# Where the found weights of a group are added in layer 0 of a graph network

**Profile.** One profiled execution on the slowest core, in us unless ns is written; L12 is line 12 of the kernel. 1 busy time (PEld: TensorE's weight loads), 2 busy tenths in 40 slices (PEclk: granted clock), 3 DMA queues, 4 the chain that ended last, 5 costly groups with the idle time before them and its releaser, 6 DMA issues.

```text
span 2409.5 us, 41670 instructions
## 1 busy us (share of the span) xinstructions
PE 1875.5 (78%) x6754; PEld 1228.8 (51%) x6755; DVE 1334.3 (55%) x4858; ACT 237.9 (10%) x480; POOL 1396.2 (58%) x1511
## 2 busy tenths in 40 slices
PE   3479967777787788868889996788999947778764
PEld 2245544333444445535667663456775625567543
DVE  6683363454555556614456673345566615467776
ACT  2003200000011111100001111000111200000000
POOL 4300047665554546267777774777777567777772
PEclk9589969688888989967899998789999969898888
DMA  5002243233333333445556554455654454455332
GB/s 155 0 1 96 96 140 102 85 105 110 108 104 101 117 101 118 119 155 161 169 182 230 158 154 127 152 171 175 221 189 149 132 195 152 150 177 192 112 118 58
DMA packets 143833, 321.47 MB, mean 133 GB/s; under 512 B 55401, under 2 KB 66779, under 8 KB 143378
## 3 DMA queue, kind: packets, MB, share of 16 engines
q0 software_dynamic: 65664, 179.39, 26.1%
q10 hardware_dynamic: 67046, 128.78, 14.8%
q1 hardware_dynamic: 10972, 11.51, 1.6%
HBM read 253.64 MB, written 65.94 MB: 133 GB/s over the span
## 4 chain that ended last, share of the span: by engine, by line
PE 46%; issue 14%; DVE 14%; POOL 10%; DMA 7%; DVEq 5%; POOLq 1%; ACT 1%; ACTq 0%; SPq 0%
PE acc L670 21%; PE hp L598 11%; POOL space L452 9%; DMA space<-h_rows,idx_now 7%; PE acc L659 3%; PE pw L696 3%; PE pw L634 3%; DVEq L264 2%; PE rowb L679 2%; PE acc L619 2%; DVE S L1389 2%; DVE S L1285 1%; DVE small L1234 1%; DVE S L1402 1%; DVE small L1238 1%
## 5 line engine op out<-in xcount | busy, mean ns | idle before, releaser
L452 POOL DMA_INDIRECT space<-h_rows,idx_now x1368 | 1330.3, 972 | 612.2 <-issue 390.9
L670 PE MATMUL acc<-space,S 128*128 x3432 | 953.8, 425 | 193.1 <-SPq L340 154.6
L670 PEld LDWEIGHTS acc<-space,S 128*128 128x128 f32 x3432 | 674.0, 209 | 418.8 <-issue 321.0
L1402 DVE TENSOR_SCALAR S<-iota,ecol 128x128 f32<-128x128 f32 x1224 | 378.2, 366 | 520.3 <-PE acc L670 409.5
L598 PE MATMUL hp<-held,XT 128*128 128x512 f32 (+1 forms) x800 | 372.5, 609 | 4.7 <-ACT XT L789 4.7
L1389 DVE SCALAR_TENSOR_TENSOR S<-iota,ecol,rowb 128x128 f32<-128x128 f32 x492 | 153.7, 347 | 180.8 <-PE acc L670 164.3
L598 PEld LDWEIGHTS hp<-held,XT 128*128 128x128 f32 x800 | 154.4, 197 | 161.7 <-issue 154.6
L428 POOL COPY idx_now<-idx 128x20 int32 x76 | 19.6, 258 | 298.1 <-DMA h_rows<-hst 297.8
L659 PE MATMUL acc<-held,XT 128*128 128x256 f32 (+1 forms) x388 | 127.5, 460 | 53.9 <-issue 53.9
L800 ACT ACTIVATE hst<-hp 128x512 f32<-128x512 f32 x200 | 119.4, 597 | 482.9 <-PE hp L598 477.6
L659 PEld LDWEIGHTS acc<-held,XT 128*128 128x128 f32 x388 | 83.3, 226 | 101.6 <-issue 92.3
(11 more groups left out here) (329 smaller groups left out, 1330.4 us busy)
## 6 DMA issues: line engine op xcount, KB each, us to landing
h_rows<-hst ACTq DMA_DIRECT2D x100, 512.0 KB, 3.2
space<-h_rows,idx_now POOLq DMA_INDIRECT x1368, 2.8
space<-h_rows ACTq DMA_DIRECT2D x39, 512.0 KB, 4.3
space<-adj_rows ACTq DMA_DIRECT2D x75, 256.0 KB, 4.8
inv_rows<-h_rows ACTq DMA_DIRECT2D x36, 512.0 KB
adj_rows<-space ACTq DMA_DIRECT2D x8, 800.0 KB
x_rows<-X ACTq DMA_DIRECT2D x1, 3200.0 KB, 10.2
held<-x_rows ACTq DMA_DIRECT2D x1, 3200.0 KB, 13.1
```

What stands on the lines that cost most here:

```text
L452: pool.indirect_dma_start(ring[:, k, :], None, h_gather, bass.IndirectOffsetOnAxis(ap=idx_now[:, k:k + 1], axis=0)).then_inc(landed[k], 16)
L670: nc.tensor.matmul(accs[t % 2][:, 0:D], S[:, at * J + j, :], ring[:, bass.ds((c + j) % SLOTS, 1), :].rearrange("p a d -> p (a d)"), start= ...
L1402: v.tensor_scalar(S[:, at * J + j, :], iota[:, t * P:(t + 1) * P], dst_c[:, bass.ds(c + j, 1)], inv_c[:, bass.ds(c + j, 1)], ALU.is_equal, ...
```

**Starting point.**

| what | value |
|---|---|
| time, median of 3 runs | 2408.72 us (2405.29 to 2410.63) |
| the profiled execution | 2411.19 us, span 2409.5 us |
| busy: PE, DVE, POOL, ACT | 1875.5, 1334.3, 1396.2, 237.9 us |
| layer 0's visits (350 to 1012 us): PE, DVE, POOL busy | 509.46, 350.58, 363.74 us |
| granted PE clock in that stretch | 0.87 |
| selections of layer 0, L1389 | 492, 347 ns each |
| the add of found weights, L1395 | 123, 166 ns each; idle ahead of them 35.9 us |
| rowb products, L679 | 123, 422 ns each |

**Reference program.**

```python
cnt = cnt.at[dst, edge_type].add(1.0)
inv_deg = 1.0 / jnp.maximum(cnt[dst, edge_type], 1.0)
for l in range(DEPTH):                       # DEPTH = 4
    h = jnp.einsum('ni,rio->rno', X, W)
    msg = h[etype, src] * inv_deg[:, None]
    agg = jax.ops.segment_sum(msg, dst, num_segments=X.shape[0])
    out = agg + X @ root + bias
    out = (out - mu) * rsqrt(var + EPS) * gamma + beta
    X = elu(out) + X
```

**Modification.** The add of `found` to `inv_c` becomes a function of its own. In a tile's loop and in its last group it is done for the group before, behind the second of the four selections; for a tile's last group it is done at the end of that group, as before. A tile's first group has no add in it.

```diff
+            def add_found(c, w):
+
+                dve.wait_ge(s["S_ready"], w + (J + 1))
+                dve.wait_ge(s["inv_add"], w + (J + 1))
+                dve.sem_inc(s["passed"], 1)
+                v.tensor_tensor(inv_c[:, bass.ds(c, J)], inv_c[:, bass.ds(c, J)], found[:, bass.ds(w % (2 * J), J)], ALU.add).then_inc(s["inv_add"], J)
+
-            def find(t, c, w, at, back):
+            def find(t, c, w, at, back, earlier=None):
...
-                dve.wait_ge(s["S_ready"], w + (J + 1))
-                dve.wait_ge(s["inv_add"], w + (J + 1))
-                dve.sem_inc(s["passed"], 1)
-                v.tensor_tensor(inv_c[:, bass.ds(c, J)], inv_c[:, bass.ds(c, J)], found[:, bass.ds(w % (2 * J), J)], ALU.add).then_inc(s["inv_add"], J)
+                    if j == 1 and earlier:
+                        add_found(*earlier)
...
                 with dve.Fori(lo_t + J, last_t, J) as c:
-                    find(t, c, w_t + c, 1 - t % 2, 1)
+                    find(t, c, w_t + c, 1 - t % 2, 1, (c - J, w_t + c - J))
                 if t + 1 < NT:
                     selector(t + 1)
-                find(t, last_t, w_t + last_t, t % 2, 0)
+                find(t, last_t, w_t + last_t, t % 2, 0, (last_t - J, w_t + last_t - J))
+                add_found(last_t, w_t + last_t)
```

**After the run.** New time over old: 1.0073, so slower.

The changed kernel takes 2429.01 us (median of 6 runs, 2425.34 to 2432.8) against 2409.68 us for the kernel before (6 runs, the three of the table above among them): a ratio of 1.0073, 95% interval 1.0053 to 1.0092. It is slower by about 18 us.

The account below looks back on a forecast made before the run. PE and DVE waiting for one another in layer 0's loop set its length, so whatever delays the fourth selection lengthens it. Sum: 2408.7 + 8.5 (turns) + 2 (last groups) - 1 (selector) = 2418 us, between 2409 and 2427 in 8 of 10 cases.

Parts of the forecast that it names:

- That the add was off the path before and comes onto it: Layer 0's loop: the add began 0.63 us after the fourth selection, outside the ring; its new place is ahead of the fourth.
- the ring of waits: Layer 0's loop: DVE's selections wait for PE's matmuls to release buffers, PE's product for the fourth selection, 71.2 us in all.
- The slack of 0.11 us: Before a turn's fourth selection, which comes 0.40 us after the third while the others follow every 0.29 to 0.30 us.
- The cost of the add in its new place, 0.12 us for each of 71 turns: Layer 0's loop: each turn grows by 0.05 to 0.19 us, taken as 0.12, which gives 8.5 us.
- The last groups, 2 us: The add in the middle of a tile's last group: about 24 at roughly 0.08 us reach PE, 2 us more.
- The number of turns, 71: Layer 0's loop: 71 of 123 products of weight rows waited for DVE, and each of these turns would grow.
- The selector's earlier start, 1 us back: Ahead of a tile's last group the selector may start earlier by the add and its wait; 1 us counted back.
- The way to a faster kernel, by the 35.9 us in which the add had waited: Tile ends: this wait held them up; some 0.3 us for each of 25 tiles return, 2401 us; chance of over 0.2% faster 0.10.

**Why the prediction was right in its direction and wrong in its size.**

The forecast was 2418 us, between 2409 and 2427, where the kernel before had taken 2408.7. The changed kernel takes 2429.01 us: slower, as forecast, but by 18 us where the terms of the forecast come to 9.5.

The main cause: in layer 0's loop, PE and DVE wait for one another once a turn. DVE builds four selections (`S`), and PE waits for the fourth before it makes `rowb`, the weights for the next four. The change put an add, with its waits and address work, between the second and the third selection, ahead of the fourth. The second and third selections moved from 0.29 to 0.71 us apart; 0.11 us of that was slack, and each turn grew by 0.30 us (3.25 to 3.55). With the same add behind the fourth selection the kernel took 2408.1 us against 2409.0 before, a ratio of 0.9995 (0.9973 to 1.0016), where the change as made has 1.0073 (1.0053 to 1.0092).

**That the add was off the path before and comes onto it: right.** The prediction said so from the ring of waits. Taking it away from the end of a group brought nothing: with the add postponed but behind the fourth selection, it starts 0.45 us behind that selection instead of 0.63, and the kernel takes the same time.

**The slack of 0.11 us: right.** The fourth selection stood 0.40 us behind the third where 0.29 would do. After the change it follows at 0.28 us, and a turn's growth of 0.32 us in the timeline is 0.43 of added spacing less 0.11. The kernels with less in that place bear it out: 0.15 and 0.18 us of added spacing made turns 0.03 and 0.06 us longer.

**The cost of the add in its new place, 0.12 us for each of 71 turns: the step that failed.** The forecast allowed 0.16 us of add and up to 0.30 with the waits and address work, less the slack, and took a middle value, 0.12 us net. It measured 0.42 us gross and 0.30 to 0.32 net. The forecast took most of the queue's work to run beside the engine's; in the loop it does not. Two long fulfilled waits and their count, alone in that place, made 0.15 us (0.44 against 0.29). Waits and add together with all places fixed made 0.18 us (0.47), and that kernel was all but as fast as before, 1.0012 (0.9995 to 1.0029). The computed places made the other 0.24 us. With a constant table read at the same computed place instead of `found`, the spacing stayed at 0.71 us and the ratio at 1.0084, so no wait for freshly written data is behind it. In the trace it is 0.133 and 0.04 us of work in DVE's queue for each postponed add, where the add before had 0.065.

The Trainium skill, "Perfetto Trace Analysis", section "Sequencer Loop", says that a sequencer pushes engine instructions into a queue and executes control instructions itself. The trace agrees: 0.17 us of L1385 in DVE's queue stand between the second selection and the add.

The Trainium skill, "VectorE: DVE Perf Modes", section "The DRAIN you can't avoid", measured eight copies at 13.88 us with a semaphore after each or only after the last, so that it cost nothing extra. Here two fulfilled waits with a count cost nothing between the selections of a tile's last group (0.27 us apart with and without them), which agrees, and 0.15 us between those of a turn; for the loop the measurement decides.

**The last groups, 2 us: missed by a factor of four.** They grew by 8.3 us (57.5 to 65.8 in sum, median 2.25 to 2.49), and of the 8.7 us between the forecast's 9.5 and the 18.2 of layer 0 these 6.3 are the largest part by the two executions before and after. The forecast let 0.08 us of each add reach PE. But the selections of these groups came back to back every 0.27 us with no matmul to wait for, so they had no slack; the middle spacing went to 0.56 us. Of these 0.29 us the waits made nothing, the add with fixed places 0.07 and its computed places 0.22. The stretches between tiles did not take it back (301.5 and 301.4 us). With these groups' add put behind the fourth selection and the loop's left as changed, layer 0 took 668.1 us, against 674.5 with both and 656.3 before.

**The number of turns, 71: left open.** 71 was the number of times that PE waited for a selection. Between the executions before and after, the 48 turns that are not the first of their tile grew by 9.1 us, and the 25 first ones by 0.8 (125.1 to 125.9). That looks as if 71 were too high and hid part of the miss: the forecast's 8.5 us for the turns came out nearly right although each turn grew by more than twice what it said. But the sum of the first turns lay anywhere between 116.1 and 126.0 us in the eight kernels, once each. Held against the kernel with the add behind the fourth selection, which is as fast as the one before, the changed kernel has 9.8 us more in the first turns, 7.2 in the others, 4.8 in the last groups and 2.2 less between tiles. So the cost by turn is sure, and how the 18 us divide among the kinds of groups is not.

**The selector's earlier start, 1 us back: not seen in the sum.** The selector, the instruction ahead of a tile's last group, started earlier (0.27 us behind the last turn's fourth selection against 0.84), but the next selection needed PE's `rowb` anyhow: 25 such waits with 16.0 us after the change, 2 with 3.7 before. It came 1.39 us behind that fourth selection in most tiles, where it had been 1.45, but the stretches sum up to 36.7 us both times.

**The way to a faster kernel, by the 35.9 us in which the add had waited: did not happen.** They fell to 17.3 us, and the kernel got nothing for them. With the add behind the fourth selection they fell to 14.0 us, and that kernel takes the same time as the one before.

**What to carry to other kernels.**

Where two engines wait for one another once a turn, find the instruction that releases the partner, and keep work that nobody waits for behind it, even where it looks idle there. Price such work by the whole distance that it puts between its neighbours, with the waits and the computed addresses, not by the time of the instruction: here 0.42 us for an add of 0.16 in a turn of the loop, and 0.29 us in a tile's last group. What the slack in the ring covers is free and the rest is paid in each turn: with fixed addresses the work put in 0.18 us against 0.11 us of slack and cost 0.06, with computed ones it put in 0.42 and cost 0.30.

**What was not expected of the hardware.**

- A wait that is fulfilled is not always free in DVE's queue: two of them and a count of a semaphore put 0.15 us between two selections of a turn (0.44 against 0.29), and nothing between those of a tile's last group (0.27 both times). What makes the difference was not tested.
- Address work is hardly hidden: an add with its three places computed from postponed counters, 0.17 us of work in the queue, held the next selection back 0.24 us more than one with fixed places; the two places in `inv_c` were 0.08 of it and the one in `found` 0.16. How these divide between the arithmetic and the longer issue of the instruction was not separated.
